# Attention outputs with channels on partitions, and denominators summed outside TensorE

### Which function is being tuned?

```python
# layer 0, per image: c = 256 channels, n = 64*64 = 4096 pixels
q = wq @ xf + bq;  k = wk @ xf + bk;  v = wv @ xf + bv      # q, k: 32 channels
scores = einsum('bdi,bdj->bij', q, k)
attn = softmax(scores, axis=-1)
out = einsum('bcj,bij->bci', v, attn)
x = out.reshape(b, c, h, w) + x
# layer 1: two branches (3x3 convolutions, a spectral transform), channel attention,
# an upsampling by two and a 1x1 convolution; the change leaves its arithmetic alone
```

### What does the change do?

The values are now the stationary operand, two blocks of 128 channels a tile, and the 512 queries' probabilities move, three products for each block. The output of a group then lies in two banks with channels on partitions; two pairs of banks take turns, so the loop runs over two groups. There are no columns of ones and no transposes. The denominators are summed over the tiles in SBUF: GpSimd adds the high and low halves of 13 tiles of a group, VectorE those of the other 19 (of all 32 in an image's last group) from PSUM. GpSimd adds both sums, and one fp32 product with a matrix of ones adds over the partitions and spreads the result to all of them. VectorE takes its reciprocal, 128x512, multiplies the two output banks by it, and adds bias and image, one of these steps between two tiles of the next group. The maxima are spread over 27 tiles instead of 24, and in the first image GpSimd prepares the second layer's weights in pieces between its sums.

```diff
-MAX_TILES = 24
-MAX_AT = [(t - 1) * NT // MAX_TILES - (t - 2) * NT // MAX_TILES if 1 < t <= MAX_TILES + 1 else 0 for t in range(NT)]
+MAX_TILES = 27
+MAX_AT = [(2 if t in (7, 11, 15, 19, 23) else 1) if 0 < t <= MAX_TILES else 0 for t in range(NT)]
+POOL_TILES = tuple(range(5, 30, 2))
...
 # TensorE
-                for qt in range(QT):
...
-                    pe.matmul(ps[:, qt, 0:VC], hi, vhi_t[:, t, :], start=(t == 0), stop=False)
-                    pe.matmul(ps[:, qt, 0:C], hi, vlo_t[:, t, :], start=False, stop=False)
-                    last = pe.matmul(ps[:, qt, 0:VC], lo, vhi_t[:, t, :], start=False, stop=(t == NT - 1))
+                hi, lo = (prob[:, (t + 2) % 4, a, :] for a in range(2))
+                for c in range(CT):
...
+                    pe.matmul(o, vhi_t[:, t, ch], hi, start=(t == 0), stop=False)
+                    pe.matmul(o, vlo_t[:, t, ch], hi, start=False, stop=False)
+                    last = pe.matmul(o, vhi_t[:, t, ch], lo, start=False, stop=(t == NT - 1))
+                last.then_inc(p_used, 1)
...
+            def denominators(b, g, bank):
+                pe.wait_ge(den_s, b * (NCH - 1) + g + 1)
+                pe.wait_ge(m_free, m_base(b, g) + NT + 2)
+                pe.matmul(ps[:, bank, :], f(sel[:, :]), acc_p, start=True, stop=True).then_inc(m_ready, 1)
...
                 if not last_group:
                     scores(g + 1, 2, n0 + NT)
-                    weigh(0, n + 1)
...
-                        last = pe.transpose(ps[:, 6 + c, qt * P:(qt + 1) * P], onorm[:, qt, c * P:(c + 1) * P], ident)
+                    weigh(0, n + 1, 2 - bank, b * (2 * NCH) + 2 * g + 1)
+                    denominators(b, g, 6)
 # ScalarE
+                if sums is not None:
+                    act.wait_ge(den_p, sums)
 # VectorE
+            def low(t, n, summed=None):
+                bank = 4 + t % 2
+                dve.wait_ge(p_full, n * NT + t + 1)
+                if summed is not None:
+                    if t == 0:
+                        dve.wait_ge(p_lo, n * NT + 2)
+                        dve.tensor_copy(acc[:, :], ps[:, bank, :])
+                    elif t in summed:
+                        dve.wait_ge(p_lo, n * NT + summed[summed.index(t) - 1] + 3)
+                        dve.tensor_tensor(acc_z if t == NT - 1 else acc[:, :], ps[:, bank, :], acc[:, :], ALU.add)
+                sub(prob[:, (t + 2) % 4, 1, :], ps[:, bank, :], prob[:, (t + 2) % 4, 0, :]).then_inc(p_lo, 1)
...
+            def output_rows(b, g, bank, step):
...
+                if step == 0:
+                    dve.wait_ge(m_ready, m_base(b, g) + M_PER_GROUP)
+                    dve.reciprocal(acc_z, ps[:, 6, :]).then_inc(m_free, 1)
+                    return
...
+                if step % 2:
...
+                    dve.tensor_tensor(o, o, acc_z, ALU.mult).then_inc(o_scaled, 1)
+                else:
+                    dve.wait_ge(o_scaled, k + c + 1)
+                    dve.scalar_tensor_tensor(img[:, c, px], o, bias(BV + c), img[:, c, px], ALU.add, ALU.add).then_inc(o_free, 1)
...
+            def attend(b, g, bank, next_last=False):
+                for t in range(5, NT):
+                    tile(b, g, t, False, next_last)
+                tile_0 = (b * NCH + g + 1, ALL if next_last else MINE)
+                low(2, *tile_0)
+                output_rows(b, g, bank, 0)
+                for t in range(1, 5):
+                    tile(b, g + 1, t, next_last)
+                    output_rows(b, g, bank, t)
 # GpSimd
+            def sum_tile(b, g, k):
...
+                    pool.tensor_tensor(acc_p, acc_p, hi, ALU.add).then_inc(den_f, 1)
+                    pool.wait_ge(den_f, (b * (NCH - 1) + g) * (NPT - 1) + k)
+                    pool.tensor_tensor(acc_p, acc_p, lo, ALU.add).then_inc(den_p, 1)
...
+                pool.tensor_tensor(acc_p, acc_p, acc_z, ALU.add).then_inc(den_s, 1)
```

More of the change, by code:

```diff
@@ L35 @@
 QT = CHUNK // P
-VC = C + 2
+STG = 2 * CHUNK
 PITCH, ODD = W + 4, W // 2 + 4
@@ L125, in build @@
         mx = sb("mx", QT * NCH)
-        rden = sb("rden", QT)
         bscaled = sb("bscaled", 5)
         knorm = sb("knorm", 2 * QT * 8)
-        attn = sb("attn", P)
+        acc = sb("acc", CHUNK)
+        attn = acc[:, 0:P]
         stat = sb("stat", 8)
@@ L541, in weigh @@
-                    pe.matmul(ps[:, qt, 0:C], hi, vlo_t[:, t, :], start=False, stop=False)
-                    last = pe.matmul(ps[:, qt, 0:VC], lo, vhi_t[:, t, :], start=False, stop=(t == NT - 1))
[L543 to L548, removed]
+                        pe.wait_ge(v_lo, values + c)
+                    if reused is not None:
+                        pe.wait_ge(o_free, reused + c)
@@ new lines, in weigh @@
+                    ch = slice(c * P, (c + 1) * P)
+                    o = ps[:, bank + c, :]
+                    pe.matmul(o, vhi_t[:, t, ch], hi, start=(t == 0), stop=False)
[6 more added lines that the diff above has]
+                pe.matmul(ps[:, bank, :], f(sel[:, :]), acc_p, start=True, stop=True).then_inc(m_ready, 1)
@@ L550, in attend, with last_denominators @@
+            def last_denominators(b):
+                pe.wait_ge(m_free, b * M_PER_IMAGE + M_PER_IMAGE)
+                pe.matmul(ps[:, 7, :], f(sel[:, :]), acc_z, start=True, stop=True).then_inc(m_ready, 1)
+            def attend(b, g, bank, last_group=False):
                 n = b * NCH + g
                 n0 = n * NT
-                m0 = b * M_PER_IMAGE + 1 + g * M_PER_GROUP
+                m0 = m_base(b, g)
                 i = 0
@@ L568, in attend @@
                         scores(g + 1, t + 2 - NT, n0 + NT)
-                    weigh(t, n)
+                    weigh(t, n, bank)
                 if not last_group:
                     scores(g + 1, 2, n0 + NT)
-                    weigh(0, n + 1)
[L573 to L581, removed]
-                        last = pe.transpose(ps[:, 6 + c, qt * P:(qt + 1) * P], onorm[:, qt, c * P:(c + 1) * P], ident)
-                        if qt == QT - 1:
-                            last.then_inc(m_ready, 1)
+                    weigh(0, n + 1, 2 - bank, b * (2 * NCH) + 2 * g + 1)
+                    denominators(b, g, 6)
             def half_conv(o, w0, c, taps):
@@ L628, in spectral @@
                         pe.wait_ge(sp_lo, b * NS + S_NO(k - 1))
-                bank = 2 if k == 22 else SP_BANK
+                bank = 4 if k == 22 else SP_BANK
                 o = ps[:, bank, :]
@@ L730, in _ @@
                 scores(0, 2, b * (NCH * NT))
[L731 to L735, removed]
+                weigh(0, b * NCH, 0, None, b * (2 * NCH) + 2 * NCH - 1)
+                pe.wait_ge(v_lo, b * (2 * NCH) + 2 * NCH + 2)
+                pe.wait_ge(b_set, 6)
+                apart(pe)
+                with pe.Fori(0, NCH // 2 - 1) as g2:
+                    attend(b, 2 * g2, 0)
+                    attend(b, 2 * g2 + 1, 2)
+                attend(b, NCH - 2, 0)
+                attend(b, NCH - 1, 2, True)
+                last_denominators(b)
                 pe.wait_ge(u_lo, 6 * (U_P // U_STEP))
-                pe.wait_ge(b_set, 8)
                 apart(pe)
@@ L1190, in minus_maxima, with maxima_rows @@
                 dve.tensor_reduce(maxcol[:, 96:96 + QT], mx_t, AX.X, ALU.max, negate=True).then_inc(negmax, 1)
-            def maxima_rows(group, m):
+            def maxima_rows(group, m, bank):
                 dve.wait_ge(m_ready, m + 1)
                 dve.tensor_tensor(q_st[96:128, bass.ds(group * CHUNK, CHUNK)].rearrange("p (t q) -> p t q", t=QT),
-                                  ps[96:128, 6, 0:P].unsqueeze(1).to_broadcast([32, QT, P]),
+                                  ps[96:128, bank, 0:P].unsqueeze(1).to_broadcast([32, QT, P]),
@@ L1196, in maxima_rows, with tile @@
                                   ident[96:128, 96:96 + QT].unsqueeze(2).to_broadcast([32, QT, P]), ALU.mult).then_inc(m_free, 1)
-            def attend(b, g, last_group):
+            ALL = tuple(range(NT))
+            MINE = tuple(t for t in ALL if t not in POOL_TILES)
+            def tile(b, g, t, last_group=False, next_last=False):
                 n = b * NCH + g
[L1200 to L1223, removed]
-                if not last_group:
-                    low(1, (n + 1) * NT)
-                if not last_group:
-                    low(2, (n + 1) * NT)
-                m1 = m0 + (0 if last_group else NT + 1)
-                px = bass.ds(g * CHUNK, CHUNK)
-                for c in range(CT):
-                    dve.wait_ge(m_ready, m1 + c + 1)
-                    dve.scalar_tensor_tensor(img[:, c, px], ps[:, 6 + c, :], bias(BV + c), img[:, c, px],
-                                             ALU.add, ALU.add).then_inc(m_free, 1)
@@ new lines, in tile @@
+                m0 = m_base(b, g)
+                if not last_group:
+                    i = sum(MAX_AT[:t])
+                    for k in range(MAX_AT[t]):
+                        maxima(i + k, m0 + i + k)
+                    if t == MAX_TILES + 1:
```

(180 more changed lines are left out.)

144 lines of the change are left out of this document (52 added, 92 removed).

### Where does the old version spend its time?

How to read it: one execution, slowest core, us unless ns; L and a number is a source line. 1 busy time by engine, 2 the same in 40 slices (tenths; PEclk the granted TensorE clock), 3 DMA queues, 4 the chain that set the end, 5 groups by cost and what they waited for, 6 DMA issues and landing times.

```text
span 2804.5 us, 54948 instructions
## 1 busy us (share of the span) xinstructions
PE 2786.2 (99%) x20232; PEld 2623.2 (94%) x20232; DVE 2064.2 (74%) x3418; ACT 1530.5 (55%) x2759; POOL 542.9 (19%) x735
## 2 busy tenths in 40 slices
PE   9999999999999999999999999999999999999999
PEld 8999999998899999999889999999988999999997
DVE  7777777687777777768787777776878777776687
ACT  5555555534655555553465555555346555555534
POOL 4444002360300000226030000113602000011350
PEclk9999999999999999999999999999999999999999
DMA  3100000101200000010120000001022000000101
GB/s 111 65 13 4 0 0 0 56 1 38 95 1 0 0 0 0 0 56 1 56 77 1 0 0 0 0 0 56 2 66 66 1 0 0 0 0 0 56 1 61
DMA packets 25046, 62.11 MB, mean 22 GB/s; under 512 B 2658, under 2 KB 4964, under 8 KB 23652
## 3 DMA queue, kind: packets, MB, share of 16 engines
q1 hardware_dynamic: 24932, 60.57, 6.4%
HBM read 36.77 MB, written 20.64 MB: 20 GB/s over the span
## 4 chain that ended last, share of the span: by engine, by line
PE 92%; DVE 6%; ACT 1%; issue 0%; POOL 0%; DVEq 0%; ACTq 0%; POOLq 0%
PE ps L540 18%; PE ps L542 17%; PE ps L541 17%; PE ps L394 9%; PE ps L401 7%; PE ps L382 7%; PE ps L384 7%; PE ps L383 7%; DVE mx L1134 1%; PE ps L582 1%; PE ps L408 1%; DVE qk L1105 1%; DVE vlo L1105 0%; PE ps L418 0%; PE ps L417 0%
## 5 line engine op out<-in xcount | busy, mean ns | idle before, releaser
L1105 DVE TENSOR_TENSOR ring<-ps,ring 128x512 fp32r<-128x512 f32 (+1 forms) x1080 | 738.9, 684 | 576.5 <-ACT ps L954 549.7
L540 PE MATMUL ps<-vhi,ring 128*128 128x258 f32 x4096 | 1157.9, 283 | 0.2
L542 PE MATMUL ps<-vhi,ring 128*128 128x258 f32 x4096 | 1154.3, 282 | 0.0
L541 PE MATMUL ps<-vlo,ring 128*128 128x256 f32 x4096 | 1150.0, 281 | 0.0
L953 ACT ACTIVATE ring<-ps 128x512 fp32r<-128x512 f32 x1024 | 612.5, 598 | 806.5 <-PE ps L394 806.5
L541 PEld LDWEIGHTS ps<-vlo,ring 128*128 128x128 f32 x4096 | 772.8, 189 | 44.3
L540 PEld LDWEIGHTS ps<-vhi,ring 128*128 128x128 f32 x4096 | 773.5, 189 | 35.9 <-DVE stage L1223 6.0
L542 PEld LDWEIGHTS ps<-vhi,ring 128*128 128x128 f32 x4096 | 773.4, 189 | 0.0
L954 ACT ACTIVATE ps<-ps 128x512 f32<-128x512 f32 x1024 | 608.3, 594 | 0.0
L1129 DVE TENSOR_REDUCE mx<-ps 128x1 f32<-128x512 f32 x896 | 590.9, 680 | 0.0
L394 PE MATMUL ps<-qk 128*128 (+1 forms) x1024 | 409.7, 401 | 1.0 <-DVE ring L1105 1.0
(11 more groups left out here) (248 smaller groups left out, 3787.6 us busy)
## 6 DMA issues: line engine op xcount, KB each, us to landing
image<-x SPq DMA_DIRECT2D x32, 512.0 KB, 4.8
out<-stage SPq DMA_DIRECT2D x64, 256.0 KB, 3.5
vhi<-d_store SPq DMA_DIRECT2D x4, 1888.0 KB, 8.0
vlo<-d_store SPq DMA_DIRECT2D x4, 1888.0 KB, 12.1
qk<-qk SPq DMA_DIRECT2D x48, 64.0 KB, 1.9
stage<-weights SPq DMA_DIRECT2D x4, 472.0 KB, 3.4
d_store<-whi SPq DMA_DIRECT2D x1, 1888.0 KB, 6.0
d_store<-wlo SPq DMA_DIRECT2D x1, 1888.0 KB, 12.0
```

Of the source, the lines that this page charges most:

```text
L540: pe.matmul(ps[:, qt, 0:VC], hi, vhi_t[:, t, :], start=(t == 0), stop=False)
L541: pe.matmul(ps[:, qt, 0:C], hi, vlo_t[:, t, :], start=False, stop=False)
L542: last = pe.matmul(ps[:, qt, 0:VC], lo, vhi_t[:, t, :], start=False, stop=(t == NT - 1))
L1105: return dve.tensor_tensor(o, a, f(b_), ALU.subtract)
```

### How fast was the old version?

| | |
|---|---|
| time, median of 3 runs | 2807.11 us (2806.88 to 2807.27) |
| profiled execution | 2806.27 us, span 2804.5 us, granted clock 1.0 |
| TensorE matmul (PE) busy | 2786.2 us, 99% |
| VectorE (DVE) busy | 2064.2 us, 74% |
| ScalarE (ACT) busy | 1530.5 us, 55% |
| GpSimd (POOL) busy | 542.9 us, 19% |
| the chain that ended last | PE 92%, DVE 6%, ACT 1% |
| low half on VectorE, 128x512 (L1105, this form) | 1048 of 691 ns |
| maximum on VectorE, 128x512 (L1129) | 896 of 680 ns |
| subtraction on GpSimd, 128x1024 (L1696) | 20 of 2398 ns |
| addition or subtraction on GpSimd, 128x256 (L1647) | 24 of 818 ns |

### What was predicted before the run?

TensorE was taken to set the pace, with VectorE failing to keep up at group boundaries: 2,807 - 36 - 12 + 77 + 10 + 5 = 2,851 us. It predicted 2,850 us, range 2,775 to 2,885.

### What happened to the run time?

The edit cost 4.1% of the run time.

The changed kernel takes 2920.8 us, median of 4 runs (2919.69 to 2926.76), against 2807.0 us before (2806.34 to 2807.27, now 4 runs): 1.041 times the time, 95% interval 1.0392 to 1.0428, some 114 us more. The profiled execution has a span of 2918.8 us, against 2804.5 us.

A forecast was written before the change was run, and what follows sets the result against it.

The forecast's parts named there:

- The gain on the value products: Each key tile: six 512-column products replace twelve, gaining 0.02 to 0.06 us, taken as 0.035; 36 us over 1,024 tiles.
- The end of a group: Group's end: one fp32 product replaces eight transposes and a wait, saving 8 to 15 us; 12 in the sum.
- The length of the reciprocal: VectorE, once per group: a reciprocal of 128x512 takes 3.4 us, at 6.3 ns a column.
- 2.75 us of waits for VectorE at each of 28 boundaries between groups: Group boundaries: TensorE waits 2 us for the reciprocal, 0.75 us for work behind it; 77 us in all.
- the small terms beside it: Outside the boundaries: the four last groups add about 10 us, GpSimd's additions and first-image weights some 5 us.
- The 2 us for the reciprocal's bank: Group boundary: the second maximum product needs the bank the reciprocal reads, so TensorE waits 2 us.
- The work behind it: Next four tiles after a boundary: two products, two output rows and sums cost TensorE 0.75 us more.
- The last groups and what follows them: Four last groups, with a reciprocal at the end and averages beside a sum in every tile: about 10 us more.
- GpSimd's sums with the weights of the first image: GpSimd: two additions for each of its tiles, plus the first image's weights, add some 5 us.
- The length of GpSimd's additions: GpSimd, two additions for each of its tiles: some 1.25 us each.
- The other side: VectorE: wide reciprocal costs about 1 us, absorbed by the tiles' slack; 2,768 us; faster by over 0.2% given 0.25.

### Why was the prediction right on the direction and wrong on the size?

The prediction was 2,850 us, 2,775 to 2,885, slower; the kernel took 2920.8 us (2807.0 before), outside the range.

**The main cause.** VectorE has too much to do in the first ten tiles of each group. There a reciprocal of 128x512 (3.35 us), additions of 128x512 for the denominators (0.69 us each) and the output steps meet the low halves and maxima that were there before; VectorE is busy for 19.8 of the first 20 us of a group, and TensorE waits for it. With the reciprocals replaced by copies and all but one of VectorE's additions in a group left out, the kernel took 2796.4 us, 10 us less than before the change; with the reciprocals alone replaced, 2841.3 us, and with the additions alone left out, 2857.0 us. With the maxima begun four tiles later, so that five of eleven leave these ten tiles, and everything else kept, it took 2880.7 us, 40 us less. With the reciprocal cut in four pieces over four tiles, it took 2913.0 us, 8 us less: the long instruction itself is not what costs, the amount of work in that stretch is.

**The gain on the value products: right.** I expected 0.02 to 0.06 us a tile, took 0.035, and 0.03 was measured (1.63 us against 1.66). The new form is better for TensorE, but by 2%: six products of 512 columns, 0.23 us from start to start, stream as many columns as twelve of 256, 0.12 us apart.

**The end of a group: at the edge of its range.** A product in fp32 for the denominators was estimated at 0.4 to 0.9 us, in place of 0.79 us of transposes and a wait of 0.3. It cost 0.46 us to the next start and 0.41 us more ahead of the next but one, so 0.87 us, and the gain there is about 0.2 us a group: 6 us over 28 groups, where 12 were put into the sum. The estimate's own ends give 5 to 19 us, not the 8 to 15 that I wrote.

**The length of the reciprocal: right.** From 157 ns for one column and 353 ns for 32 I worked out 3.4 us for 512; 3.35 us were measured, 6.5 ns a column, where an addition of that shape takes 1.3. The Trainium skill (VectorE: DVE Perf Modes, section Walkthrough: the 8-slice pipeline in each mode) says that a reciprocal runs on iterative-divide operations with a repeat count of 8. The trace agrees in kind: 3349 ns against 690 ns for an addition of the same shape, 4.9 times.

**The step that failed: 2.75 us of waits for VectorE at each of 28 boundaries between groups, and the small terms beside it.** Measured, these waits are 3.8 us in a full group: 64.5 us, against 60.7 us for a group of the kernel with reciprocals and additions out. Net of the gains I had about 1.2 us a group; the trace has 2.6 us (64.5 against 61.95). The 2 us for the reciprocal's bank came (1.71 us of wait, 1.88 with the restart, 0.11 at the next instruction). The work behind it cost 1.25 us instead of 0.75, over the next six tiles. And at the end of the maxima TensorE waited again, 0.46 us before the first scores of the next group and 0.1 after it, for rows that VectorE makes; for these nothing was put down. I had followed the queues through four tiles and taken the rest of the group to be free of loss. The sum fell short by 70 us in all, and some 40 of them lie in the 24 full groups, some 20 in the last groups and the second layers, and some 10 in the first group of the first image.

The terms outside the full groups were too small too. The last groups and what follows them were put at 10 us. An image's last group grew by 2.1 us, four times, and the parts between a last group and the end of the next group 0 by 6.4 us, three times, and the last second layer by 4.0 us, 32 us together. Of the 6.4 us the reciprocal is the larger part: with copies in its place those parts took 276.6 us instead of 280.8 (274.4 before the change). VectorE's timeline shows why: the last reciprocal takes 3.36 us at the start of the second layer, and the splits (L1108, the low halves that this layer needs) come behind it. In this second layer TensorE waits for VectorE 0.7, 1.2 and 2.4 us, where before the change no such waits are recorded.

```profile
1299.01 3.36 DVE L1255 RECIPROCAL stage<-ps 128x512 f32<-128x512 f32 x1 [2.62 <-PE ps L558]
1302.47 1.30 DVE L1260 TENSOR_TENSOR ps<-ps,stage 128x512 f32<-128x512 f32 x2
1303.67 1.40 DVE L1263 SCALAR_TENSOR_TENSOR image<-ps,cst,image 128x512 f32<-128x512 f32 x2
1305.11 0.69 DVE L1122 TENSOR_REDUCE stage<-image 128x128 f32<-128x512 f32 x1
1305.71 4.62 DVE L1108 TENSOR_TENSOR vlo<-image,vhi 128x1024 fp32r<-128x1024 f32 x4
```

GpSimd's sums with the weights of the first image were put at 5 us. The first group alone grew by 14.2 us (130.8 us against 116.6). I had added up GpSimd's instructions and not asked what its queue waits for: 9.5 us of it were one wait for a transfer of weights and the write ahead of it, which held back sums, exponentials and TensorE. With that batch of weights begun six of GpSimd's tiles later the first group ended at 118.3 us and the kernel took 2910.9 us, 10 us less. Groups 1 to 6 of the first image took 3 us more than those of the second (390.5 us against 387.3), and that is not GpSimd's: in groups 2 and 4, where VectorE's loop begins anew, VectorE stands for 2.19 and 1.16 us in which it waits for nothing that the profile shows. With the weights later it did so as well (2.44 and 1.14 us). What the stop is was not tested. The length of GpSimd's additions was right: 1.29 us each, 1.25 expected. The Trainium skill (GPSIMD Engine Reference, section 3.1) has an addition on GpSimd about twice as slow as on VectorE; here it is 1290 ns against 690.

**The other side** was 2,768 us if a wide reciprocal took 1 us. It took 3.35 us, but even with a copy in its place the kernel is slower than before (2841.3 us), because of VectorE's additions. That branch had the additions for free, and they are not: with them left out and the reciprocals kept, the kernel took 64 us less than the full change.

### What carries over to other kernels?

When work is moved off the busiest engine, count the receiving engine's queue stretch by stretch, not per group: here VectorE's busy time rose to 58.1 of 64.5 us in a group, which looks like room, but in the first 20 us it was 19.8 of 20, and reciprocal, additions, maxima with low halves, and output steps met there. A sum that others must wait for should not share an in-order queue with work that waits for a transfer: here that cost 10 us. And a reciprocal costs by the column: the 512 denominators of a group took four reciprocals of 0.16 us while they lay in one column each (128x1), and take 3.35 us once they are spread over all partitions as 128x512.

### What did the hardware show beside?

TensorE's clock fell after the short waits. In the third and fourth image it went to 1.2 GHz at each of the twelve full groups' starts, less than 1 us after the wait of 1.71 us for the reciprocal. Here are the busy times of the changed kernel in that stretch of one such group, and then the stretch behind the same wait in a group of the second image (the third figure from the end is the granted clock, 1.00 being 2.4 GHz):

```profile
1709.28:1712.78 3.50, 1.81 (x8) 1.13 (x6) 3.50 (x3) 1.09 (x2) 0.00 (x0) 1.00 0.00 0
1712.78:1716.18 3.40, 3.38 (x9) 2.65 (x10) 3.40 (x6) 1.09 (x2) 0.00 (x0) 0.57 0.00 0
...
925.70:929.10 3.40, 3.40 (x15) 2.77 (x16) 3.40 (x7) 1.85 (x4) 0.00 (x0) 1.00 0.00 0
```

At the lower clock the products start 0.43 us apart instead of 0.23. Yet such groups take 64.8 us and the others 64.5: while TensorE ran slowly VectorE worked off its backlog, and TensorE's idle time in the group is 2.0 us instead of 2.6. So of the loss in these twelve groups the clock explains only some 3 us (12 x 0.25), although the mean granted clock of 0.988 by itself would stand for 35 us (0.012 x 2919). It fell at other places too, around the wait of 9.5 us in the first group and once in each of three second layers; what that cost is not measured. With reciprocals, additions or early maxima taken away the mean clock was 0.996 to 0.998, so these few us are part of what those kernels saved, of 40 us and more; of the 8 us of the reciprocal in four pieces (0.997) they are a larger share. Whether the clock falls there was not steered in any run here; in the second image five of six full groups have the same wait and the clock stays.
